# Projections: one split of query and key weights, value low parts on VectorE, gate products earlier, one wait moved

### Which function is being tuned?

```python
h = _layernorm(x) * (1 + ca) + sa
x = x + ga * attention(h)
h = _layernorm(x) * (1 + cb) + sb
x = x + gb * feed_forward(h)      # layer 0: 16 routed experts; layer 1: linear + low-rank experts
```

```python
xq = (x @ wq.T).reshape(B, T, 32, 16)
xk = (x @ wk.T).reshape(B, T, 32, 16)
xv = (x @ wv.T).reshape(B, T, 32, 16)
xq, xk = rotary_pos_emb(xq), rotary_pos_emb(xk)
```

### Which lines change?

Batch 1's gate products move from the projection phase to the end of the expert phase, with that phase's own copy of the gate row; the projection phase loads no gate row. Query and key weights, eight chunks, are loaded and split in a row, ahead of batch 1's square root on ScalarE and ahead of every rotation on GpSimd; the value weights are a set of their own, with high parts still by ScalarE and low parts now by VectorE. TensorE waits for the key and value weights chunk by chunk instead of for all four, and VectorE splits batch 1's rows one piece earlier. In the last phase VectorE's wait for the gate rows stands behind the first three low parts of the output projection instead of before them. (A helper is also renamed from `pool` to `low`, and one caller and one parameter follow.)

```diff
--- before.py
+++ after.py
@@ -241,13 +241,17 @@
         for t in tiles:
             sync.dma_start(self.g.x[:, t, :], self.x_dram[t * P:(t + 1) * P, :]).then_inc(self.x_in[t], 16)
 
+    def dve_gate(self, dve, b):
+
+        self.gate.ready(dve)
+        for t in range(b * TT, (b + 1) * TT):
+            dve.tensor_tensor(self.xn[:, t, :], self.g.y[:, t, :], self.gate.out[:, 0, b, :], ALU.mult)\
+               .then_inc(self.gated, 1)
+
     def dve_sum(self, dve, b):
 
-        g, tiles = self.g, range(b * TT, (b + 1) * TT)
-        self.gate.ready(dve)
-        for t in tiles:
-            dve.tensor_tensor(self.xn[:, t, :], g.y[:, t, :], self.gate.out[:, 0, b, :], ALU.mult).then_inc(self.gated, 1)
-        for t in tiles:
+        g = self.g
+        for t in range(b * TT, (b + 1) * TT):
             if self.x_in is not None:
                 dve.wait_ge(self.x_in[t], 16)
             dve.wait_ge(self.gated, t + 1)
@@ -282,6 +286,7 @@
         link = Chain(dve, self.chain)
         for b in range(B):
             if self.gate is not None:
+                self.dve_gate(dve, b)
                 self.dve_sum(dve, b)
             for t in range(b * TT, (b + 1) * TT):
                 if self.gate is not None:
@@ -1329,6 +1334,7 @@
             add(3)
             link = Chain(dve, norm.chain)
             dve.wait_ge(s_["added"], 2 * TT)
+            norm.dve_gate(dve, 0)
             norm.dve_sum(dve, 0)
             for t in range(TT):
                 dve.wait_ge(norm.summed, t + 1)
@@ -1339,6 +1345,8 @@
             norm.linked = link.n
             for t in range(TT + 1, NT):
                 add(t)
+            dve.wait_ge(s_["added"], 2 * NT)
+            norm.dve_gate(dve, 1)
 
 
 
@@ -1371,27 +1379,29 @@
             act.wait_ge(self.raw_in[n % self.ring], (n // self.ring + 1) * 16)
             act.activation(self.items[n][1], self.raw[n % self.ring], ACT.Copy).then_inc(self.hi_done, 1)
 
-    def pool(self, pool, ns):
+    def low(self, eng, ns):
         for n in ns:
             _, hi, lo = self.items[n]
-            pool.wait_ge(self.hi_done, n + 1)
-            pool.tensor_tensor(lo, self.raw[n % self.ring], hi.bitcast(F32), ALU.subtract).then_inc(self.split, 1)
-
-
-def layer1_projections(nc, g, norm, gate_dram, weights, rope1):
+            eng.wait_ge(self.hi_done, n + 1)
+            eng.tensor_tensor(lo, self.raw[n % self.ring], hi.bitcast(F32), ALU.subtract).then_inc(self.split, 1)
+
+
+def layer1_projections(nc, g, norm, weights, rope1):
 
 
     with ExitStack() as ctx:
         g.sem = semaphores(nc, ctx)
         sb = lambda n, s, t=F32: ctx.enter_context(nc.sbuf_tensor(f"p1_{n}", s, t))
         sem = lambda n: g.sem(f"p1_{n}")
-        norm.gate = GateRows(nc, g, "rows1b", gate_dram, (1,), g.k1[:, NT - 1:NT, :].rearrange("p n (b d) -> p n b d", b=B))
         norm.parts[1] = g.v1[:, 0:KT, :, :].rearrange("p k h w -> p k (h w)")[:, :, T:]
         w = [sb(f"w_{p}", [P, 2, KT, D], F32R) for p in ("hi", "lo")]
-        chunks = Weights(nc, ctx, g, "p1", [(weights[c * KT + k], w[0][:, c % 2, k, :], w[1][:, c % 2, k, :])
-                                            for c in range(3) for k in range(KT)], 3 * KT,
-                         raw=[g.k1[:, r // 2, r % 2 * 512:(r % 2 + 1) * 512] for r in range(2 * KT)] +
-                             [g.v1[:, KT + r // 2, r % 2 * PAD // 2:(r % 2 + 1) * PAD // 2, :]
+        def split_of(c):
+            return [(weights[c * KT + k], w[0][:, c % 2, k, :], w[1][:, c % 2, k, :]) for k in range(KT)]
+
+        chunks = Weights(nc, ctx, g, "p1", split_of(0) + split_of(1), 2 * KT,
+                         raw=[g.k1[:, r // 2, r % 2 * 512:(r % 2 + 1) * 512] for r in range(2 * KT)])
+        values = Weights(nc, ctx, g, "p1v", split_of(2), KT,
+                         raw=[g.v1[:, KT + r // 2, r % 2 * PAD // 2:(r % 2 + 1) * PAD // 2, :]
                               .rearrange("p h w -> p (h w)") for r in range(KT)])
         trig = sb("trig", [P, 2, 2, TT])
         by_cos, by_sin = g.y[:, 0:2, :], g.y[:, 2:4, :]
@@ -1403,12 +1413,9 @@
 
         @block.sync
         def _(sync):
-            for k in range(KT):
-                chunks.load_one(sync, k)
-            norm.gate.load(sync)
-            for n in range(KT, 3 * KT):
-                chunks.load_one(sync, n)
+            chunks.load(sync)
             sync.dma_start(trig[:, :, :, :], rope1).then_inc(s_["trig_in"], 16)
+            values.load(sync)
 
         @block.gpsimd
         def _(pool):
@@ -1428,23 +1435,16 @@
 
             pair = lambda x: x.rearrange("p (h i two) -> p h i two", h=H1, two=2)
             pad(g.q1, slice(0, NT), 0.0)
-            chunks.pool(pool, range(KT))
-            pool.wait_ge(s_["padded"], 1)
+            chunks.low(pool, range(2 * KT))
+            pool.wait_ge(chunks.split, 2 * KT)
+            pad(g.k1, slice(0, TT), 1.0)
+            pool.wait_ge(s_["padded"], 2)
             for n in range(2 * NT):
-                if n == TT:
-                    pool.wait_ge(chunks.split, 2 * KT)
-                    pad(g.k1, slice(0, TT), 1.0)
-                    pool.wait_ge(s_["padded"], 2)
-                if n == 2 * TT + 1:
-                    pool.wait_ge(norm.normed, NT)
+                if n == 2 * TT:
                     pad(g.k1, slice(TT, NT), 1.0)
                 if n == 3 * TT:
                     pool.wait_ge(s_["padded"], 3)
                 rotate(n)
-                if n < KT:
-                    chunks.pool(pool, (KT + n,))
-                if n >= 3 * TT:
-                    chunks.pool(pool, (2 * KT + n - 3 * TT,))
 
         @block.tensor
         def _(pe):
@@ -1478,9 +1478,12 @@
                     norm.pe(pe, (1,))
                 if t % TT == 0:
                     pe.wait_ge(norm.split_lo, (t // TT + 1) * KT)
-                    pe.wait_ge(chunks.split, (c + 1) * KT)
                 pe.wait_ge(freed[n % 4], n // 4)
                 for k in range(KT):
+                    if (t, c) == (0, 1):
+                        pe.wait_ge(chunks.split, KT + k + 1)
+                    if (t, c) == (0, 2):
+                        pe.wait_ge(values.split, k + 1)
                     mm = three_passes(pe, g.bank[4 + n % 4][:, :], [rows_of(x, n, k) for x in (g.hh, g.hl)],
                                       [x[:, c % 2, k, :] for x in w], k, k == 0, k == KT - 1)
                 mm.then_inc(s_["mm"], 1)
@@ -1489,7 +1492,7 @@
         def _(act):
             for k in range(KT):
                 norm.act_hi(act, k)
-            chunks.act(act, range(KT))
+            chunks.act(act, range(2 * KT))
             norm.act_root(act, 1)
             act.wait_ge(s_["trig_in"], 16)
             for r, (t, c) in enumerate(rotated):
@@ -1498,12 +1501,10 @@
                     act.wait_ge(s_["odd"], r - 1)
                 act.activation(by_cos[:, r % 2, :], g.bank[4 + r % 4][:, :], ACT.Copy,
                                scale=trig[:, c, 0, t % TT:t % TT + 1]).then_inc(s_["cos_done"], 1)
-                if r < KT:
-                    chunks.act(act, (KT + r,))
                 if r == TT:
                     norm.act_affine(act, 1)
                 if r >= 3 * TT:
-                    chunks.act(act, (2 * KT + r - 3 * TT,))
+                    values.act(act, (r - 3 * TT,))
 
         @block.vector
         def _(dve):
@@ -1520,7 +1521,7 @@
                 bank = g.bank[4 + n % 4]
                 dve.wait_ge(s_["mm"], n + 1)
                 if (t, c) == (0, 2):
-                    dve.wait_ge(chunks.split, 3 * KT)
+                    dve.wait_ge(values.split, KT)
                     dve.memset(g.v1[:, :, :, HD1:], 1.0).then_inc(s_["ones"], 1)
                 if c == 2:
                     dve.tensor_copy(g.v1[:, t, :, 0:HD1], bank[:, :].rearrange("p (h d) -> p h d", h=H1))\
@@ -1531,8 +1532,10 @@
                     dve.wait_ge(s_["odd"], n - 1)
                 dve.tensor_scalar(by_sin[:, n % 2, :], bank[:, :], trig[:, c, 1, t % TT:t % TT + 1], None, ALU.mult)\
                    .then_inc(freed[n % 4], 1)
-                if n == TT + 1:
+                if n == TT:
                     norm.dve_split(dve, (1,))
+                if n >= 3 * TT:
+                    values.low(dve, (n - 3 * TT,))
 
 
 def layer1_attention(nc, g, o_chunks, o_high):
@@ -2085,10 +2088,10 @@
                 dve.tensor_tensor(final[:, t % 2, :], gated[:, t % 2, :], g.x[:, t, :], ALU.add)\
                    .then_inc(s_["final"], 1)
 
-            rows.ready(dve)
             o_rest(0)
             o_rest(1)
             o_rest(2)
+            rows.ready(dve)
             o_gate(0)
             o_rest(3)
             o_gate(1)
```

More of the change, by code:

```diff
@@ L1869, in _ @@
                 if t:
-                    chunks.pool(pool, (t - 1,))
-            chunks.pool(pool, range(NT - 1, 2 * KT + 1))
+                    chunks.low(pool, (t - 1,))
+            chunks.low(pool, range(NT - 1, 2 * KT + 1))
             pool.wait_ge(s_["small_in"], 32)
@@ L2295, in build @@
```

(2 more changed lines are left out.)

### Where does the old version spend its time?

The page is one execution under the profiler, slowest core; times in us unless marked ns, Lnnn a source line. Parts: engine busy times, 40 slices in busy tenths (PEclk is TensorE's granted clock), DMA queues, the critical chain, the costliest instruction groups (busy, mean ns, idle before and its releaser), DMA issues. The chain is left out here.

```text
span 1556.7 us, 22452 instructions
## 1 busy us (share of the span) xinstructions
PE 1350.9 (87%) x7500; PEld 1006.8 (65%) x7500; DVE 873.1 (56%) x2371; ACT 793.8 (51%) x1796; POOL 495.9 (32%) x487
## 2 busy tenths in 40 slices
PE   4799999999999999999987499999448879998688
PEld 1678788877788877887776454666236634443576
DVE  5566666666666666666664650111562266764564
ACT  3476766667666666676665131222133156665331
POOL 1652532524325343253320012111436212122450
PEclk9899999999999999999998689999778999999899
DMA  7210100101001001016000663553520000000301
GB/s 256 55 55 15 45 18 8 50 20 41 22 1 55 21 27 35 1 48 220 11 1 1 252 236 132 181 182 115 170 95 0 14 8 9 2 1 2 129 14 41
DMA packets 53891, 100.70 MB, mean 65 GB/s; under 512 B 7405, under 2 KB 15869, under 8 KB 53779
## 3 DMA queue, kind: packets, MB, share of 16 engines
q1 hardware_dynamic: 47939, 82.44, 16.1%
q0 software_dynamic: 5120, 16.78, 3.0%
q10 hardware_dynamic: 720, 0.06, 0.0%
HBM read 76.17 MB, written 23.09 MB: 64 GB/s over the span
## 5 line engine op out<-in xcount | busy, mean ns | idle before, releaser
L593 POOL TENSOR_TENSOR a_turned<-a_by_cos,a_by_sin 128x512 f32<-128x512 f32 x80 | 103.0, 1288 | 406.6 <-DVE a_by_sin L775 406.6
L733 ACT ACTIVATE a_probs<-a_probs,a_negmax 128x128 f32<-128x128 f32 (+3 forms) x256 | 143.2, 559 | 126.1 <-DVE a_negmax L792 124.9
L792 DVE CUSTOM_DVE_ANT_0 a_probs<-banks,shade 128x128 f32<-128x128 f32 (+3 forms) x256 | 124.5, 486 | 72.3 <-PE banks L101 68.9
L1763 DVE CUSTOM_DVE_ANT_0 banks<-banks,shade 128x128 f32<-128x128 f32 (+3 forms) x256 | 117.2, 526 | 57.4 <-PE banks L1637 57.3
L741 ACT ACTIVATE a_probs<-a_probs,a_rsum 128x128 f32<-128x128 f32 (+3 forms) x256 | 140.8, 550 | 0.0
L808 DVE TENSOR_TENSOR a_pt_lo<-banks,a_pt_hi 128x512 fp32r<-128x512 f32 x160 | 105.3, 682 | 35.3 <-ACT a_pt_hi L748 34.6
L99 PE MATMUL banks<-a_wo_hi,a_o_hi 128*128 128x512 f32 x256 | 107.6, 420 | 15.0 <-issue 15.0
L775 DVE TENSOR_TENSOR a_by_sin<-a_plain,a_table 64x512 f32<-64x512 f32 x160 | 119.2, 745 | 2.2
L599 POOL TENSOR_TENSOR a_qk_lo<-a_turned,a_qk_hi 128x512 fp32r<-128x512 f32 x80 | 105.5, 1321 | 25.1 <-ACT a_qk_hi L718 25.1
L802 DVE RECIPROCAL a_rsum<-a_rowsum 128x1 f32<-128x1 f32 x256 | 42.0, 164 | 121.4 <-ACT a_probs L733 118.2
L1708 ACT ACTIVATE a_probs<-banks 128x512 f32<-128x512 f32 (+1 forms) x192 | 83.9, 536 | 48.0 <-PE banks L1648 47.8
(11 more groups left out here) (325 smaller groups left out, 3355.3 us busy)
## 6 DMA issues: line engine op xcount, KB each, us to landing
a_raw<-in_chunks SPq DMA_DIRECT2D x72, 256.0 KB, 2.7
rows_in<-a_nought SPq DMA_DIRECT2D x64, 128.0 KB, 1.9
w<-in_w SPq DMA_DIRECT2D x16, 512.0 KB, 9.0
xs<-rows_in SPq DMA_DIRECT2D x32, 256.0 KB, 2.6
rows_out<-e_prod POOLq DMA_DIRECT2D x32, 256.0 KB, 2.7
wmod_first<-in_wmod SPq DMA_DIRECT2D x24, 256.0 KB, 9.1
k<-in_l_chunks SPq DMA_DIRECT2D x20, 256.0 KB, 5.6
w<-in_w SPq DMA_DIRECT2D x16, 256.0 KB, 9.2
```

Source lines behind the costliest of these rows:

```text
L593: pool.tensor_tensor(turned[:, n % 2, :], by_cos[:, :], by_sin[:, :], ALU.add).then_inc(s_["roped"], 1)
L733: act.activation(p_, p_, ACT.Exp, scale=-1.0, bias=negmax[:, n % ring:n % ring + 1], accum_out=rowsum[:, n % ring:n % ring + 1]).then_inc( ...
L792: dve.tensor_tensor_reduce(out=probs[:, unit % 2, h, 0:w], in0=score_banks[n % 3][:, 0:w], in1=g.shade[:, TT * P - w:], scale=-1.0, scalar ...
L1763: dve.tensor_tensor_reduce(out=unmasked, in0=unmasked, in1=g.shade[:, TT * P - w:], scale=-1.0, scalar=-NEG, op0=ALU.add, op1=ALU.min, acc ...
```

### How fast was the old version?

| what | us |
|---|---|
| time, median of 3 runs (1558.98 to 1561.33) | 1559.55 |
| the profiled execution, its own time | 1558.38 |
| its span | 1556.7 |
| busy: PE / DVE / ACT / POOL | 1350.9 / 873.1 / 793.8 / 495.9 |

### What was predicted before the run?

In the projections and at the output projection's head, TensorE's pauses were taken to set the end. Projections gain 23.9 us and the moved wait 5.3: 1559.55 - 29.2 = 1530.3 us, range 1525 to 1538.

### Faster or slower?

Change in run time: -1.8%.

The changed kernel takes 1532.41 us (median of 4 runs, 1530.83 to 1533.15) against 1560.44 us before in the same comparison (1558.98 to 1561.44). The ratio is 0.982, 95% interval 0.9803 to 0.9837: 28.0 us faster. The profiled execution took 1531.75 us, its span is 1530.0 us against 1556.7.

What follows compares the result with a forecast made beforehand.

Steps and rivals of the forecast that it cites:

- The first step: Projection phase, before the key pieces: TensorE's 14.09 us pause goes, with low parts near 1155 and first sine product near 1157.
- The second step: First key piece after that pause: 2.72 us at full clock instead of 4.99, a gain of 2.3 us.
- The third step: Before the value pieces: pause of 5.14 us falls to about 0.4, gaining 4.7, and the slow restart's 2.6 goes.
- The fourth: End of the expert phase: VectorE's 2.6 us of added gate products make it end about 0.4 us later.
- The projections' net: Projection phase gains: 14.1 + 2.3 + 4.7 + 2.6 + 0.6 - 0.4 = 23.9 us.
- small stalls: Projection phase: minor TensorE stalls besides the two pauses and their restarts, put at 0.6 us of gain.
- The fifth: Head of output projection: TensorE starts 6.8 us earlier, later weight chunks take back about 1.5; gain 5.3 us.
- the strongest way to end slower: Projections: 240 matmuls without pause granted the lower clock, 48 us lost, time near 1578; slower overall given chance 0.015.

### Why was the prediction right, and where its steps missed?

The forecast was 1530.3 us, in a range of 1525 to 1538; measured were 1532.41. The main cause of the gain is that TensorE's pauses at three places are gone or small, with work unchanged: 14.09 us before the key pieces became 2.69, 5.14 before the value pieces became 0.19, 7.75 at the head of the output projection became 0.98, and with the first two went the restarts at the lower clock.

The first step said that TensorE's pause before the key pieces, 14.09 us, would vanish, since the key weights' low parts and VectorE's first sine product would both be ready before the query passes end. That was right for the low parts (11.50 us of work from 1145.69, ready at 1157.2 where 1155 was forecast; the query passes end at 1159.3) and wrong for the end of the chain on VectorE. The forecast had VectorE's first sine product, which frees the PSUM bank for the first key piece, near 1157; it came at 1161.15, and 2.69 us of the pause stayed. The term left out is that VectorE's chain runs beside GpSimd's back-to-back subtractions. Four sums took 5.74 us instead of 2.48, 3.3 more. Four small steps on 128x4 numbers behind them took 4.0 more: 0.85, 0.76 and 1.21 us (instead of 0.17, 0.16 and 0.16) beside the subtractions, and 1.84 (instead of 0.17) beside a memset that pads the keys. Together that is 7.3 us; 4.2 of it reached the sine product against the forecast, in which batch 1's square root waits for ScalarE's last key chunk. With the subtractions replaced by memsets the four sums took 2.49 us, VectorE's rows were done 4.3 us earlier in the phase, and it was VectorE that waited for TensorE's query pieces, 3.08 us. With the key low parts held back, so that GpSimd was idle beside the small steps, these took 0.16 and 0.17 and VectorE again waited for TensorE (0.27 us), though the sums still took 5.76: the slow sums alone would have been hidden behind the query passes.

The Trainium skill, "SBUF — State Buffer", section "Who interferes with whom", states that "a DVE instruction with two SBUF inputs contends with a GpSimd instruction that reads SBUF", not with one that only writes it, and that `tensor_scalar` can enter a two-port mode that contends with GpSimd. This case's traces agree: the two-input sums were slowed by subtractions, four two-input low parts of batch 0 took 2.50 us beside a memset, the one-input statistics took 2.46 us beside subtractions as before, and the step that took 1.84 us beside the memset is a `tensor_scalar`; in which mode it ran, no trace shows.

Which part removed the rest is bounded by halves of the change. Only the gate products moved: the pause fell to 10.60 us and the kernel gained 3.4 us. Only the gate products put back into the changed kernel: the pause was 5.60 us and the kernel lost 5.1 us (by ratios whose intervals overlap). The split of both weights in one go is thus the larger part; it was not run by itself, and by difference (28.0, less 7.2 for the moved wait, 2.8 for the value weights and 3.4 to 5.1 for the gate products) it is worth 13 to 15 us, with an uncertainty of several us, since each term carries its own. The traces give about the same. From ScalarE's first high part to the last value copy the phase took 99.55 us before and 76.74 in the changed kernel, 95.66 with only the gate products moved, 83.52 with only these put back, and 81.11 with the value low parts back on GpSimd. Less the 4.4 us of the value weights, the split is worth 14.5 us next to the moved gate products and 11.7 without them.

The second step, that the slow restart after that pause (2.3 us) goes with it, held: the first key piece took 2.85 us at granted clock 1.00, where it had taken 4.99 at 0.53. Where the pause was 5.60 us, with only the gate products back, it took 4.64. The length of one pause doesn't settle it, though: 2.69 us of standing left the clock up here, while 0.97 and 1.87 us close together, with the value weights' low parts back on GpSimd, were followed by 5.1 us at 0.70. The Trainium skill, "TensorE: Matmul & The Clock Gate", section "What's actually happening", states that "the default state is throttled, and activity releases the throttle"; the trace agrees, with 0.53 behind the pause of 14.09 us and 1.00 from 1162 to 1217, where TensorE stands for no more than 0.19 us.

The third step, that VectorE's low parts of the value weights remove 4.7 of the 5.14 us before the value pieces and 2.6 us of slow restart, held: 0.19 us are left, 4.95 are gone, and TensorE's next 22 matmuls ran at clock 1.00. From the last key piece's end to the last value copy it was 29.99 us before and 22.27 after, 7.7 less; 4.95 of this is the pause, so the restart was worth 2.8. With the low parts put back on GpSimd TensorE waited 2.84 us there and the span grew by 3.0.

The fourth, that 2.6 us of products on VectorE end the expert phase only 0.4 us later, held: 0.43. The projections' net was forecast at 23.9 us and came to 22.4 (22.81 - 0.43). The 2.69 us left of the first pause are more than that difference. Part of it came back elsewhere: small stalls, put at 0.6 us without a row, gave about 1.5 (the query passes took 13.61 us instead of 14.02, and from batch 1's transposes to the end of the last key piece it was 31.86 us instead of 32.89).

The fifth, the moved wait, was right in mechanism and mis-sized. TensorE's first product came 6.78 us earlier, as forecast (6.8), but the 1.5 us that later weight chunks were to take back were 0.5 (6.31 us gained to the end). With the wait moved alone the kernel took 1552.42 instead of 1561.86 us (7.2 faster by the ratio over all runs), and 7.05 us were gained from the phase's start to the end of the span. So this term was 5.3 in the sum and 6.3 to 7.1 on the chip. That the total came so close is in part luck: the projections gave 1.5 us less than forecast and this phase about 1 us more.

In the profiled executions drift outside the changed phases took 0.89 us ahead of them and 1.10 in the attention: 22.4 + 6.3 - 2.0 is the 26.7 us by which the spans differ. The loss that the prediction named as the strongest way to end slower, the lower clock for a TensorE without pauses, did not come: granted clock 1.00 from 1162 to 1217.

### What carries over to other kernels?

An engine that makes operands for a later stage should not interleave them with work that waits for other engines: with four low parts of 1.3 us each behind a rotation TensorE stood for 10.6 us, and when they were done in a row beforehand it never waited for them. When VectorE and GpSimd are made to overlap more, price VectorE's two-input operations from rows where GpSimd is reading at the same time, not from rows where it is idle, and price the short steps too: here four of them cost 4.0 us more, four full-size sums 3.3. A wait belongs directly before its first user: moved behind three operations that did not need its data, it gave 7 us by itself.

### What did the runs show of the hardware that was not expected?

VectorE's busy time in the profile seems to hold its wait for GpSimd: a step on 128x4 numbers reads 1.84 us beside a memset and 0.17 us without, with no idle time before it, and in two kernels it ends within 0.03 us of the end of the memset. GpSimd pays too: 11.50 us for eight subtractions beside VectorE's sums where eight at the rate of the kernel before (1.24 us each) make 9.9, and the first halves of its rotations read 1.15 to 1.18 us instead of 0.86 where one of VectorE's value low parts had begun 0.2 us before them.

A weight chunk that landed about 1.3 us later in one execution (ScalarE took up the third chunk 3.46 us after the first, 2.19 in the changed kernel) cost TensorE 1.32 us of standing and another 1.0 of lower clock among the query passes, as much as the effect under test. So a gain of 2 to 3 us in this phase is read from several timed runs and from the pauses, not from one span.
